# One sequence's second half laid between the pieces of the next one's first half, and turned probabilities taken by VectorE alone

**Profile.** The page is one execution under the profiler, slowest core; times in us unless marked ns, Lnnn a source line. Parts: engine busy times, 40 slices in busy tenths (PEclk is TensorE's granted clock), DMA queues, the critical chain, the costliest instruction groups (busy, mean ns, idle before and its releaser), DMA issues.

```text
span 2268.7 us, 36346 instructions
## 1 busy us (share of the span) xinstructions
PE 1752.2 (77%) x10600; PEld 1439.1 (63%) x10600; DVE 1398.9 (62%) x4003; ACT 873.2 (38%) x2215; POOL 758.8 (33%) x680
## 2 busy tenths in 40 slices
PE   6688764116637579899899898887989989989888
PEld 6566554115425466777686776775677777777677
DVE  2368876774116677567558558557756755855855
ACT  2233211001201148248337436534824733733652
POOL 1023321302742265125216306416513521530640
PEclk8588875555878789899899899998999989989999
DMA  6264414102544420010010010031001001001001
GB/s 223 87 189 136 139 49 128 38 0 77 103 58 168 161 63 20 20 39 20 19 39 20 10 48 20 11 106 31 20 20 39 20 19 39 20 10 48 20 10 47
DMA packets 128403, 132.41 MB, mean 58 GB/s; under 512 B 33672, under 2 KB 118448, under 8 KB 127184
## 3 DMA queue, kind: packets, MB, share of 16 engines
q1 hardware_dynamic: 85968, 79.43, 11.7%
q10 hardware_dynamic: 36096, 42.08, 5.4%
q0 software_dynamic: 6144, 8.52, 2.3%
HBM read 82.60 MB, written 47.42 MB: 57 GB/s over the span
## 4 chain that ended last, share of the span: by engine, by line
PE 36%; issue 9%; DVE 8%; POOL 7%; ACT 3%; SPq 1%; ACTq 0%; DVEq 0%; DMA 0%; POOLq 0%; PEldq 0%
PE layer_bank L124 10%; PE layer_bank L125 10%; PE layer_bank L126 10%; POOL layer_rden L1543 3%; PE layer_bank L1929 2%; ACT layer_scores L1849 2%; POOL layer_qkT_r L1550 2%; PE layer_bank L2021 1%; POOL layer_qkT L1545 1%; PE layer_bank L2033 1%; DVE layer_o L1675 1%; POOL layer_o L1554 1%; PE layer_bank L1980 1%; DVE layer_o L1676 1%; DVE layer_scores L1616 1%
## 5 line engine op out<-in xcount | busy, mean ns | idle before, releaser
L1534 POOL TENSOR_TENSOR layer_along_t<-layer_along_t,layer_scores 128x1024 f32<-128x1024 f32 x64 | 174.0, 2719 | 349.6 <-DVE layer_scores L1617 344.1
L1849 ACT ACTIVATE layer_scores<-layer_scores,layer_nmax 128x256 f32<-128x256 f32 (+1 forms) x512 | 240.6, 476 | 19.9 <-DVE layer_nmax L1701 18.2
L124 PE MATMUL layer_bank<-layer_wqkv_high,layer_hT 128*128 128x512 f32 x384 | 158.0, 411 | 37.8 <-DVE layer_wqkv_low_r L1601 27.4
L1885 ACT ACTIVATE layer_scores<-layer_bank,layer_b_g 128x512 f32<-128x512 f32 x96 | 66.0, 687 | 297.8 <-PE layer_bank L126 297.8
L1701 DVE CUSTOM_DVE_ANT_0 layer_scores<-layer_bank,layer_mask 128x256 f32<-128x256 f32 (+1 forms) x512 | 165.0, 387 | 19.5 <-PE layer_bank L2005 18.6
L124 PE MATMUL layer_bank<-layer_hT,layer_w_high 128*128 128x512 f32 x352 | 146.7, 417 | 31.5 <-DVE layer_oT L1690 31.5
L125 PE MATMUL layer_bank<-layer_wqkv_low_r,layer_hT 128*128 128x512 f32 x384 | 153.5, 400 | 0.0
L126 PE MATMUL layer_bank<-layer_wqkv_high,layer_oT 128*128 128x512 f32 x384 | 153.2, 399 | 0.0
L2033 PE MATMUL layer_bank<-keep_ident,layer_scores 128*128 128x128 f32 x896 | 129.0, 288 | 31.0 <-DVE layer_o L1676 27.5
L125 PE MATMUL layer_bank<-layer_oT,layer_w_high 128*128 128x512 f32 x352 | 145.8, 414 | 0.0
L126 PE MATMUL layer_bank<-layer_hT,layer_w_low_r 128*128 128x512 f32 x352 | 145.7, 414 | 0.0
(11 more groups left out here) (318 smaller groups left out, 4695.5 us busy)
## 6 DMA issues: line engine op xcount, KB each, us to landing
layer_y<-y SPq DMA_DIRECT2D x18, 512.0 KB, 3.8
mlstm_m<-running_max SPq DMA_DIRECT2D x8, 1024.0 KB, 8.6
layer_along_t<-x SPq DMA_DIRECT2D x16, 512.0 KB, 4.1
y<-layer_o ACTq DMA_DIRECT2D x16, 512.0 KB, 3.3
out<-layer_along_t ACTq DMA_DIRECT2D x16, 512.0 KB, 5.5
expert_rows<-router_row ACTq DMA_DIRECT2D x8, 528.0 KB, 4.6
nrm_ctx<-ctx SPq DMA_DIRECT2D x8, 512.0 KB, 7.4
nrm_x<-x SPq DMA_DIRECT2D x8, 512.0 KB, 7.9
```

What stands on the lines that cost most here:

```text
L124: nc.tensor.matmul(out, wh, dh, start=start, stop=False)
L1534: nc.gpsimd.tensor_tensor(T1[i][:], T1[i][:], T2[i], ALU.add).then_inc(*roped.up())
L1849: ins = nc.scalar.activation(x, x, ACT.Exp, bias=nmax[k % RB][:, w:w + 1], scale=-1.0, accum_out=sums[k // 2 % COUPLE_BUFS][:, w, k % 2:k ...
```

**Timings so far.**

| what | value |
|---|---|
| time of the profiled execution / its span | 2270.43 us / 2268.7 us |
| TensorE busy in the whole span | 1752.2 us (77%) |
| VectorE / ScalarE / GpSimd busy | 1398.9 / 873.2 / 758.8 us (62 / 38 / 33%) |
| 1869 to 2038 us, a stretch of 169 us inside the phase: TensorE, VectorE, ScalarE, GpSimd busy | 153.23, 106.12, 85.27, 62.85 us |
| 780 to 2268 us, nearly the phase: TensorE, VectorE, ScalarE, GpSimd busy share | about 87, 64, 50, 36% (1296.57, 953.97, 741.27, 539.60 of 1488 us) |
| granted TensorE clock, 1869 to 2038 us | 0.93 |
| VectorE's operations for queries or keys of one tile (twice a tile) | 0.66, 0.41 and 0.41 us |
| VectorE's scaling of a tile's queries | 0.68 us |

**Computes.**

```python
def _layer(x, wqkv, qs, ksc, wo, lg, lb, w1, b1, w2, b2):
    h = shift_token(x)                       # second half of the features, one row later
    q, k, v = jnp.split(h @ wqkv, 3, axis=-1)          # 8 heads of 64
    q = l2norm(q) * qs
    k = l2norm(k) * ksc
    q, k = rotary_xpos(q, k)
    o = local_attention(q, k, v)             # each window of 128 looks at itself and the one before
    x = x + o @ wo
    h = shift_token(x)
    mu = h.mean(-1, keepdims=True)
    var = h.var(-1, keepdims=True)
    h = (h - mu) / jnp.sqrt(var + 1e-05) * lg + lb
    a, g = jnp.split(h @ w1 + b1, 2, axis=-1)          # 682 each
    x = x + (a * jax.nn.gelu(g, approximate=False)) @ w2 + b2
    return x
for l in range(2):
    x = _layer(x, wqkv[l], q_scale[l], k_scale[l], wo[l], ln_g[l], ln_b[l], w1[l], b1[l], w2[l], b2[l])
# the block's result is added to its input: x = x + tanh(g_ffn[1]) * block(layernorm(x))
```

**Patch.** The loops over layers and pairs are gone: the program is written out for 17 steps (`ITEMS` is 16, 2 layers by 8 sequences). Step `i` does the front half of item `i` (queries, keys, values, attention) and the back half of item `i - 1` (output product, norm, hidden layer), piece by piece in turn, on every engine. Semaphore values are constants (`Tally`, `Line`) where they were computed from loop registers. VectorE copies both banks of turned probabilities. The late half of the shifted rows is copied from PSUM to SBUF by ScalarE before the norm, the last residual addition moves from VectorE to GpSimd, the stores move from ScalarE's queue to SyncE's, and only layer 2 stores to `out`. Weights of the second layer are loaded and split one by one, each when its last user is done. The amount of matrix work is the same.

```diff
+ITEMS = LAYERS * B
...
+        for i in range(ITEMS + 1):
+            b, front, back = i - 1, i < ITEMS, i > 0
...
+            groups += tile(0) + rest(*[(("wo", b, g), "V") for g in range(NT // 2)])
+            groups += tile(1) + rest((("late", b), "S"))
+            groups += tile(2) + heads(0) + tile(3) + heads(1)
+            groups += rest(*[(("nT", b, k), "V") for k in range(KD)])
+            groups += heads(2) + hid(0) + heads(3) + hid(1) + scores(0) + hid(2) + scores(1) + turned(0)
+            groups += hid(3, 4) + inv(0) + weighed(0) + scores(2) + turned(1) + scores(3) + inv(1) + weighed(1)
+            groups += hid(5) + turned(2) + inv(2) + weighed(2) + turned(3) + rest((("w2", b, 0), "V"))
+            groups += [(("hT", i + 1, k), "V") for k in range(KD)] if i + 1 < ITEMS else []
+            groups += inv(3) + rest((("w2", b, 1), "V")) + weighed(3)
...
             @block.vector
...
-                                name = ("pT", k - PLAG, 1)
-                                v.wait_ge(*ring.ready(t, name))
-                                nc.vector.tensor_copy(PT[(k - PLAG) % TR][:, 2:4], ring.bank(name)[:].rearrange("p (w b j) -> p w b j", w=2, b=2)).then_inc(*ring.out(name))
...
+                def turned_probs(i, h):
+                    name = ("pT", i, h, 0)
+                    v.wait_ge(*line.ready(name))
+                    nc.vector.tensor_copy(flat3(PT[(i * LH + h) % TR])[:, P:4 * P], line.bank(name)[:, P:4 * P]).then_inc(*line.out(name))
+                    name = ("pT", i, h, 1)
+                    v.wait_ge(*line.ready(name))
+                    nc.vector.tensor_copy(PT[(i * LH + h) % TR][:, 2:4], line.bank(name)[:].rearrange("p (w b j) -> p w b j", w=2, b=2)).then_inc(*line.out(name))
...
             @block.scalar
...
-                            if PLAG <= k < U + PLAG:
-                                name = ("pT", k - PLAG, 0)
-                                act.wait_ge(*ring.ready(t, name))
-                                part = ring.bank(name)[:, P:4 * P]
-                                nc.scalar.activation(PT[(k - PLAG) % TR][:].rearrange("p w b j -> p (w b j)")[:, P:4 * P], part, ACT.Copy).then_inc(*ring.out(name))
...
             @block.tensor
...
+                turn_y(0)
+                for i in range(ITEMS + 1):
+                    b, front, back = i - 1, i < ITEMS, i > 0
+                    if front:
+                        tile(i, 0)
+                    if back:
+                        times_wo(b)
+                    if front:
+                        tile(i, 1)
+                    if back:
+                        shift_late(b)
+                    if front:
+                        tile(i, 2)
+                        turn_heads(i, 0)
+                        tile(i, 3)
+                        turn_heads(i, 1)
+                    if back:
+                        turn_normed(b)
+                    if front:
+                        turn_heads(i, 2)
+                    if back:
+                        times_w1(b, 0)
+                    if front:
+                        turn_heads(i, 3)
+                    if back:
+                        times_w1(b, 1)
+                    if front:
+                        scores(i, 0)
+                    if back:
+                        times_w1(b, 2)
+                    if front:
+                        scores(i, 1)
+                        turn_probs(i, 0)
+                    if back:
+                        times_w1(b, 3)
+                        times_w1(b, 4)
+                    if front:
+                        turn_inverses(i, 0)
+                        weigh(i, 0)
+                        scores(i, 2)
+                        turn_probs(i, 1)
+                        scores(i, 3)
+                        turn_inverses(i, 1)
+                        weigh(i, 1)
+                    if back:
+                        times_w1(b, 5)
+                    if front:
+                        turn_probs(i, 2)
+                        turn_inverses(i, 2)
+                        weigh(i, 2)
+                        turn_probs(i, 3)
+                    if back:
+                        times_w2(b, 0)
+                    if i + 1 < ITEMS:
+                        turn_y(i + 1)
+                    if front:
+                        turn_inverses(i, 3)
+                    if back:
+                        times_w2(b, 1)
+                    if front:
+                        weigh(i, 3)
```

More of the change, by code:

```diff
@@ L1269, with __init__, up, now @@
 PAIRS_H = INNER // P
-SMALL, TABLES = 16 * 7, 16 * 4
 FAR = -3.0e38
[L1274 to L1282, removed]
+ITEMS = LAYERS * B
+class Tally:
+    def __init__(self, sem):
+        self.sem, self.n = sem, 0
+    def up(self, by=1):
+        self.n += by
+        return self.sem, by
+    def now(self):
+        return self.sem, self.n
+    def at(self, k):
+        return self.sem, k
+class Line:
+    def __init__(self, banks, groups, full, emptied):
+        self.banks, self.names, self.who = banks, [g for g, _ in groups], dict(groups)
+        assert len(self.who) == len(groups)
+        self.index = {g: i for i, g in enumerate(self.names)}
+        self.rank, count = {}, {}
+        for g, w in groups:
+            count[w] = count.get(w, 0) + 1
+            self.rank[g] = count[w]
+        self.full = Tally(full)
+        self.emptied = {w: Tally(emptied(w)) for w in count}
+    def bank(self, name):
+        return self.banks[self.index[name] % 8]
+    def before(self, name):
+        i = self.index[name]
+        return self.moved(self.names[i - 8]) if i >= 8 else None
+    def filled(self, name):
+        assert self.full.n == self.index[name], name
+        return self.full.up()
+    def ready(self, name):
+        return self.full.at(self.index[name] + 1)
+    def out(self, name):
+        t = self.emptied[self.who[name]]
+        assert t.n == self.rank[name] - 1, name
+        return t.up()
+    def moved(self, name):
+        return self.emptied[self.who[name]].at(self.rank[name])
 def layer_phase(nc, A, K):
@@ L1291, in layer_phase @@
     two = range(STREAMS)
[L1292 to L1303, removed]
+    RB, TR, TB, COUPLE_BUFS = 4, 3, 2, 4
+    hidden_names = lambda m: ("g", "a") if m < MH - 1 else ("ga",)
     with R.stack:
@@ L1391, in layer_phase @@
[L1391 to L1398, removed]
@@ L1405, in layer_phase @@
[L1405 to L1412, removed]
@@ L1424, in layer_phase @@
[L1424 to L1433, removed]
+        groups = [(("hT", 0, k), "V") for k in range(KD)]
@@ L1436, in layer_phase @@
         yb = rows(K.y_d[:, :])
+        wide = lambda x, shape: x.broadcast_to(shape)
+        hf = LD // 2
         with nc.Block() as block:
@@ L1486, in _ @@
+                for s in two:
+                    sp.wait_ge(stored[s], 16 * ITEMS // 2)
             @block.gpsimd
@@ L1576, in _, with split @@
             @block.vector
             def _(v):
-                def low_hT(t):
-                    for s in two:
-                        for k in range(KD):
-                            name = ("hT", s, k)
-                            v.wait_ge(*h_high.at(t, s * KD + k + 1))
-                            high, low = hT(s, k)
-                            nc.vector.tensor_tensor(low, ring.bank(name)[:], plain(high), ALU.subtract).then_inc(*ring.out(name))
+                def split(l, name):
+                    W, loads, parts = weights[name]
+                    v.wait_ge(*whigh[name].at(l + 1))
+                    for c in parts:
+                        ins = nc.vector.tensor_tensor(W[1][:, :, c], W[2][:, :, c], plain(W[0][:, :, c]), ALU.subtract)
+                    ins.then_inc(*wsplit[name].up())
@@ L1778, in _, with raise_weights, high_hT @@
             @block.scalar
             def _(act):
+                def raise_weights(l, name):
+                    W, loads, parts = weights[name]
+                    act.wait_ge(win[name], loads * (l + 1))
+                    for c in parts:
+                        ins = nc.scalar.activation(W[0][:, :, c], W[2][:, :, c], ACT.Copy)
+                    ins.then_inc(*whigh[name].up())
+                def high_hT(i):
+                    for k in range(KD):
+                        name = ("hT", i, k)
+                        act.wait_ge(*line.ready(name))
+                        nc.scalar.activation(hT(i % 2, k)[0], line.bank(name)[:], ACT.Copy).then_inc(*h_high.up())
@@ L1898, in _ @@
-                for s in two:
-                    act.wait_ge(*stored[s].at(LAYERS * PAIRS, 0))
+                high_hT(0)
+                raise_weights(0, "wqkv")
+                act.wait_ge(win["small"], 16 * 6 * LAYERS)
+                for i in range(ITEMS + 1):
+                    b, front, back = i - 1, i < ITEMS, i > 0
+                    if back:
+                        high_oT(b, 3)
+                    if front:
+                        tile(i, 0)
+                        tile(i, 1)
```

(144 more changed lines are left out.)

1057 lines of the change are left out of this document (503 added, 554 removed).

**Forecast.** TensorE was taken as the fullest engine in the layer phase, with waits to fill. Fifteen passes at 85 us (1,275 us), two unfilled halves (58 and 48) and weight splits (10) gave 1,391 us, 75 less: 2,200 us predicted, range 2,125 to 2,275.

**After the run.** The edit cost 4.0% of the run time.

The changed kernel took 2365.28 us (median of 4 runs, 2363.59 to 2371.14) against 2275.58 us before: ratio 1.0401, 95% interval 1.0376 to 1.0425. The profiled execution took 2371.14 us, its span 2369.4 us.

The account below looks back on a forecast made before the run.

Parts of the forecast that it names:

- 73 us of real issue; 19 us a pass are waits and small gaps.: TensorE, old layer phase: of 92 us a pass, about 73 are product issue and 19 are waits and small gaps.
- pass of 85 us: Forecast length of one sequence pass of the layer phase after the change, against 92 us before; 15 passes make 1,275 us.
- 7 us of waiting in the tile stage, 5 us around the softmax, a pass of 85 us.: TensorE's expected waits per new pass: 7 us among query and key tiles, 5 us around the softmax; pass 85 us.
- The softmax term: Attention's softmax, new order: 5 us of waiting expected around it in each pass.
- The tile term: Query and key tiles: VectorE about 5 us a tile against TensorE's 4.2, norm work between tiles; 7 us waiting a pass.
- VectorE takes 128 more copies, near 60 us.: Turned probabilities: VectorE takes 128 copies costing ScalarE 0.48 us each; about 4 us a pass, near 60 us in all.
- First front, last back, weight splits: 58, 48 and 10 us.: Outside the 15 passes: unfilled first front half about 58 us, last back half 48 us, weight splits 10 us.
- The sum of 1,391 us: Forecast length of the whole layer phase after the change, 75 us less than before.
- the last term: Weight splits in the layer phase, forecast at 10 us.
- The strongest way to the other side: VectorE's queue, with all turned-probability copies, delays TensorE: pass 92 us, 22 us ramp, about 2,300 us; chance of slower 0.18.

**Why the prediction was wrong.**

The forecast was 2,200 us, 75 us faster; the kernel took 2365 us, 90 us slower than the 2276 us of before.

**The cause.** The out-of-step order is what costs the time. With the order alone and ScalarE still copying, the kernel took 2432 us, 7.1% over the kernel before; with VectorE's copies alone it took 2251 us, 0.8% under it. A pass (the front half of one sequence and the back half of the previous one) took 95.6 us against 90.45 a sequence before, and TensorE's waits in it 14.5 us against 9.6, which is 4.9 of the 5.1 us. The order puts the previous sequence's norm steps around the last tile of queries and keys on VectorE, and the hidden layer behind both on TensorE. From the third tile's rotation to the first hidden product is a chain of 18.9 us, nearly all on VectorE: rotating two tiles, two sums of squares, eight normalizing steps, the affine step, the scaling and the low parts. TensorE has only some 8 us of work beside it, and waits 10.9 us in every pass, then issues the next products at 1.2 GHz. The longest of these waits, for the low parts of the normed rows, is the one that the change was to shorten: it went from 31.5 us in all to 91.4. In the old order all of TensorE's waits together were 19.2 us for two sequences, none longer than 3.9 us. Putting the affine step and the low parts ahead of the last tile's inverse norms and scaling, and nothing else, took 50 us off. The rest of what came with the order (written-out loops, a copy moved to ScalarE, an addition moved to GpSimd, stores on another queue) was not run alone.

**A second part of the cause.** Some of VectorE's work in the chain is stretched by GpSimd: the scaling of the last tile's queries meets a running GpSimd addition and ends only after it, 2.77 us in place of 0.68. Moving that one addition of 2.35 us to where GpSimd idles took 43.5 us off, with no change to VectorE's list. The Trainium skill, page "SBUF — State Buffer", section "Who interferes with whom", says that VectorE's instructions with two SBUF inputs contend with a GpSimd instruction that reads SBUF, and its scalar operations when they run in a two-port mode do too, over a shared port pair that is an exclusive lock; in the two-port mode the second to issue blocks fully. The traces here agree: the scaling has two SBUF inputs, and ends 0.56 us after GpSimd does. The sum of squares, with one input, took its 1.21 us beside a running GpSimd addition. The two edits work on the same wait (in the swapped kernel the scaling comes after the low part, and takes 0.69 us), so their 50 and 43.5 us do not add up; both together were not run. How much of the 50 us is order and how much is hold is open.

**"73 us of real issue; 19 us a pass are waits and small gaps."** This was the step that failed first. The waits listed for TensorE in the old order come to 9.6 us a pass of 90.45; the other 80.9 us were issue and gaps too small to be listed, as are 81.1 of the new pass. The 73 us are products times their best spacing, all at 2.4 GHz, while the granted clock was 0.94 in that pair; by my estimate from these two figures that is some 5 of the 8 us, and the rest was not traced. So the change was thought to have 19 us a pass to win, and had 9.6. This term alone makes 8.1 of the 10.6 us by which the pass of 85 us was too short.

**"7 us of waiting in the tile stage, 5 us around the softmax, a pass of 85 us."** Measured: 10.9 and 3.6 us, on 81.1 us of issue: 95.6 us. The softmax term was near. The tile term was worked out as throughput, 5 us a tile against 4.2 (the 4.2 stands in no row; 18 wide products at 0.23 us give 4.1); it is latency, a chain through one engine with little of TensorE's work beside it. Sums of squares shortened from 1.21 to 0.28 us left the time unchanged, 2371 us. That fits a chain and not a throughput, but in the chain itself the saved time went into waiting for GpSimd, so it proves nothing by itself.

**"VectorE takes 128 more copies, near 60 us."** Given as a cost, it is a gain: 19 us in the old order, 67 us in the new against ScalarE's copies as I placed them. In the new order ScalarE's copies brought TensorE a wait of 62.2 us; ScalarE is the fuller of the two there, 22.9 us of 26 against VectorE's 17.0 in the softmax stretch of the changed kernel, copies included. In the old order the listed waits of a pair hardly changed, 18.4 against 19.2 us, and the granted clock rose from 0.94 to 0.96; why it did is open.

**First front, last back, weight splits: 58, 48 and 10 us.** Measured 62.1 and 65.4 us, and some 6 us beside the passes. The sum of 1,391 us measured 1,567 (802.5 to 2369.4 us). Of the 176 us between them about 159 are the 15 passes, 21 these two halves, and the last term gave 4 back. The last back half alone has a wait of 9.35 us for the norm, with nothing to fill it.

**The strongest way to the other side** was a pass of 92 us for VectorE's queue, at about 2,300 us. The direction came true and the engine was right, but not the work named, the copies: what holds TensorE is the place of the norm and of the last tile's scaling in that queue.

**What to carry to other kernels.**

Before interleaving two stages to fill an engine, write down the longest chain of other engines' work that one of its steps waits for in the new order, and what it has to do beside that chain; here a VectorE that was 62% busy on average still made TensorE wait 10.9 us a pass. And count what there is to win from the listed waits, not as the rest over a count of ideal issue. When a short VectorE instruction is several times its usual length in one place only, look at GpSimd's row at that time before making anything upstream shorter.

**What the runs showed of the hardware.**

- Three forms of VectorE's instructions (a product of two SBUF operands, the clipping and the normalizing step), when they started during a long GpSimd addition of SBUF operands, ended 0.03 to 0.6 us after that addition: 16 values clipped in 0.83 us when this began 0.80 us before GpSimd's end, and in 1.77 us when it began 1.74 us before it, as against 0.17 us alone; a 128x512 product of two SBUF operands in 2.77 us as against 0.68. The profile counts it as busy time of VectorE. The sum of squares was not held: 1.21 us each time, 48 times of 64 begun during such an addition in the changed kernel. It is not new with the change either: in the kernel before the clipping took up to 0.84 us and the scaling once 1.56.
- Not every GpSimd instruction holds VectorE. Beside GpSimd's power of 8 values a row (1.64 us in the mean), a 128x512 subtraction of two SBUF operands took 0.69 us, as it does alone, and ended 0.48 us before GpSimd's, in 15 passes of the changed kernel.
- A pause costs more than its length: with the wait before the hidden layer cut from 5.8 to 3.7 us, the 12 products behind it went from 5.24 to 4.54 us. In the stretch of the long pause the granted clock was 0.69, and 0.85 in the next 17 us, where it is 1.00 in two other stretches of the pass (39 us) and 0.93 in a third. Of a pass, 13.6 us in one piece were at 1.2 GHz; they began within the wait of 2.34 us, before the wait of 5.81, and the products at their end started 0.42 us apart, against 0.23 at 2.4 GHz. The Trainium skill, page "TensorE: Matmul & The Clock Gate", section "HAM oscillation — how this bites in real kernels", tells of the same kind of loss, a matmul kernel that starts cold after every wait for data. The trace here agrees, with waits for VectorE in their place.
